# An edge mask loop on TensorE over two groups instead of four, with every one-hot built twice, and the edge loops of all engines aligned to 256 instructions

### What is the reference?

```python
f1 = relu(x[row] @ nb_W[l] + nb_b[l])
f2 = relu(x[col] @ self_W[l] + self_b[l])
h = relu(concatenate([f1, f2], axis=1) @ att1_W[l] + att1_b[l])
log_alpha = (h @ att2_W[l] + att2_b[l])[:, 0]
mask = clip(sigmoid(log_alpha) * (ZETA - GAMMA) + GAMMA, 0.0, 1.0)
rowsum = segment_sum(mask, row, num_segments=n) + 1e-06
d = clip(rowsum ** (-0.5), 0.0, 10.0)
vals = mask * d[row] * d[col]
x = segment_sum(vals[:, None] * x[col], row, num_segments=n)
out = out + x
...
return layernorm(x + out)
```

### Which lines change?

PE's loop of phase A runs over two groups instead of four. The four one-hot buffers become two pairs: `hot_a` is turned, `hot_b` is read by the row sums, and DVE builds both, `hot_a` two groups ahead and `hot_b` one group ahead, at the end of the group. The buffers are released by the turn (`a_tr`) and the row sums (`a_row`). The row terms on PE wait for `a_sum` instead of `a_add`, which stands two instructions later on DVE. In front of the loops of phases A and B, on every engine that has one, the program is padded to a multiple of 256 instructions.

```diff
@@ -199,7 +199,8 @@
             return [sb(f"{name}{h}", shape, dt) for h in range(2)]
 
         onehots = sb("onehots", [PARTS, 4 * U, PARTS], BF16)
-        onehot = [onehots[:, h * U:(h + 1) * U, :] for h in range(4)]
+
+        hot_a, hot_b = ([onehots[:, h * U:(h + 1) * U, :] for h in (first, first + 1)] for first in (0, 2))
         onehot_t = ring("onehot_t", [PARTS, U, PARTS], F32)
         look_t = [onehot_t[c % 2][:, :, :].rearrange("p k m -> p (k m)").bitcast(BF16)
                   [:, c // 2 * U * PARTS:(c // 2 + 1) * U * PARTS]
@@ -209,6 +210,7 @@
         small = ring("small", [PARTS, 8, U], F32)
         mask3 = ring("mask3", [PARTS, U, 3], BF16)
         rows_now = ring("rows_now", [PARTS, U], F32)
+        rows_a, rows_b = rows_now, ring("rows_b", [PARTS, U], F32)
 
 
         g_hot = sb("g_hot", [PARTS, U, PARTS], F32)
@@ -265,7 +267,7 @@
         a_hot, a_tr, a_trc, a_p, a_sum, a_sig, a_m3, a_row = (
             sem("a_hot"), sem("a_tr"), sem("a_trc"), sem("a_p"),
             sem("a_sum"), sem("a_sig"), sem("a_m3"), sem("a_row"))
-        a_ch, a_rows = sem("a_ch"), sem("a_rows")
+        a_ch, a_rows, a_hotb = sem("a_ch"), sem("a_rows"), sem("a_hotb")
         m_rows, m_ch, m_sqrt, m_d, m_y, m_yst = (
             sem("m_rows"), sem("m_ch"), sem("m_sqrt"), sem("m_d"), sem("m_y"), sem("m_yst"))
         g_idx, g_got, g_w, g_o, g_acc = two("g_idx"), two("g_got"), sem("g_w"), sem("g_o"), sem("g_acc")
@@ -360,6 +362,7 @@
                         sp.wait_ge(n_q[h], l * NODE_STEPS + b + 1)
                         sp.dma_start(qx_rows[:, ds((b * 2 + h) * GRP, GRP), 0:HID], q_step[h][:, :, :]).then_inc(n_qst[h], 16)
 
+                sp.addr_align(256)
                 with sp.Fori(0, QUADS) as b:
                     for j in range(3):
                         sp.wait_ge(a_got[j], (l * QUADS + b + 1) * GOT)
@@ -422,6 +426,7 @@
                     pool.wait_ge(n_qst[h], (l + 1) * (16 * NODE_STEPS))
                 pool.wait_ge(n_xst, (l + 1) * 16)
                 pool.sem_inc(pool_go, 1)
+                pool.addr_align(256)
                 with pool.Fori(0, QUADS) as b:
                     for j in range(4):
 
@@ -517,7 +523,7 @@
                     pe.wait_ge(a_hot, l * (GROUPS + 2) + (g + 1))
                     pe.wait_ge(a_trc, l * (GROUPS + 2) + g)
                     for k in range(U):
-                        last = turn(bank_t[:, k, :], onehot[j][:, k, :], ident_b[:, :])
+                        last = turn(bank_t[:, k, :], hot_a[j][:, k, :], ident_b[:, :])
                     last.then_inc(a_tr, 1)
 
                 def row_terms(h, g, *read):
@@ -532,17 +538,19 @@
                     last.then_inc(a_p, 1)
 
                 turn_hot(0, 0)
-                row_terms(0, 0, a_add[2], l * QUADS)
+                row_terms(0, 0, a_sum, l * GROUPS)
                 turn_hot(1, 1)
-                with pe.Fori(0, QUADS) as b:
-                    for j in range(4):
-                        g = b * 4 + j
-                        row_terms((j + 1) % 2, g + 1, a_add[(j + 3) % 4], l * QUADS + (b + (j > 0)))
-                        turn_hot((j + 2) % 4, g + 2)
-                        at = [pe.snap(r, min_val=0, max_val=BLOCKS - 1) for r in blk[j % 2]]
+                pe.addr_align(256)
+                with pe.Fori(0, GROUPS // 2) as b:
+                    for j in range(2):
+                        g = b * 2 + j
+                        row_terms(1 - j, g + 1, a_sum, l * GROUPS + g)
+                        turn_hot(j, g + 2)
+                        at = [pe.snap(r, min_val=0, max_val=BLOCKS - 1) for r in blk[j]]
+                        pe.wait_ge(a_hotb, l * (GROUPS + 1) + (g + 1))
                         pe.wait_ge(a_m3, l * GROUPS + (g + 1))
                         for k in range(U):
-                            last = plus(bank_r[:, ds(at[k] * 4, 3)], onehot[j][:, k, :], mask3[j % 2][:, k, :])
+                            last = plus(bank_r[:, ds(at[k] * 4, 3)], hot_b[j][:, k, :], mask3[j][:, k, :])
                         last.then_inc(a_row, 1)
                 plus(bank_r[:, 0:4], zeros_b[:, 0:PARTS], zeros_b[:, 0:4]).then_inc(m_rows, 1)
 
@@ -644,6 +653,7 @@
 
                 keep_turned(0, 0, 0)
                 keep_turned(1, 1, 0)
+                act.addr_align(256)
                 with act.Fori(0, QUADS) as b:
                     for j in range(4):
                         g = b * 4 + j
@@ -875,19 +886,20 @@
                         dve.wait_ge(n_qst[h], n * 16)
                         v.tensor_copy(q_step[h][:, :, :], both[:, :, HID:2 * HID]).then_inc(n_q[h], 1)
 
-                def build_hot(j, g, used):
-
-                    v.tensor_copy(rows_now[j % 2][:, :], row_lo[:, ds(g * U, U)]).then_inc(a_rows, 1)
-                    dve.wait_ge(a_row, l * (GROUPS + 1) + used)
-                    dve.wait_ge(a_rows, l * (GROUPS + 2) + (g + 1))
+                def build_hot(to, rows, g, n, free, signal):
+
+                    v.tensor_copy(rows[:, :], row_lo[:, ds(g * U, U)]).then_inc(a_rows, 1)
+                    dve.wait_ge(*free)
+                    dve.wait_ge(a_rows, l * (2 * GROUPS + 3) + (n + 1))
                     for k in range(U):
-                        last = v.tensor_scalar(onehot[j][:, k, :], iota_b[:, :], rows_now[j % 2][:, k:k + 1], None,
-                                               ALU.is_equal)
-                    last.then_inc(a_hot, 1)
-
-                build_hot(0, 0, 0)
-                build_hot(1, 1, 0)
+                        last = v.tensor_scalar(to[:, k, :], iota_b[:, :], rows[:, k:k + 1], None, ALU.is_equal)
+                    last.then_inc(signal, 1)
+
+                for g in range(2):
+                    build_hot(hot_a[g], rows_a[g], g, g, (a_tr, l * (GROUPS + 2)), a_hot)
+                build_hot(hot_b[0], rows_b[0], 0, 2, (a_row, l * (GROUPS + 1)), a_hotb)
                 v.memset(acc[:, :, :], 0.0).then_inc(l_end, 1)
+                dve.addr_align(256)
                 with dve.Fori(0, QUADS) as b:
                     for j in range(4):
                         h = j % 2
@@ -895,7 +907,7 @@
                         at = g * U
                         e = Steps(a_ch, (l * GROUPS + g) * 9)
                         sm, m3 = small[h], mask3[h]
-                        build_hot((j + 2) % 4, g + 2, g)
+                        build_hot(hot_a[h], rows_a[h], g + 2, g * 2 + 3, (a_tr, l * (GROUPS + 2) + (g + 1)), a_hot)
                         dve.wait_ge(a_p, l * (GROUPS + 1) + (g + 1))
                         dve.wait_ge(a_got[j], (l * QUADS + (b + 1)) * GOT)
                         v.tensor_tensor(hidden[h][:, :, :], bank_p[h], got[j][:, :, 0:HID], ALU.add).then_inc(a_add[j], 1)
@@ -917,6 +929,8 @@
                         link(v.tensor_tensor(sm[:, 4, :], sm[:, 3, :], m3[:, :, 0], ALU.subtract), e)
                         link(v.tensor_copy(m3[:, :, 1], sm[:, 4, :]), e)
                         v.tensor_tensor(m3[:, :, 2], sm[:, 4, :], m3[:, :, 1], ALU.subtract).then_inc(a_m3, 1)
+                        build_hot(hot_b[1 - h], rows_b[1 - h], g + 1, g * 2 + 4,
+                                  (a_row, l * (GROUPS + 1) + (g + 1)), a_hotb)
 
                 e = Steps(m_ch, l * 7)
                 dve.wait_ge(m_rows, l + 1)
```

### What did one profiled run look like?

One profiled execution on the slowest core, in us unless ns is written; L12 is line 12 of the kernel. 1 busy time (PEld: TensorE's weight loads), 2 busy tenths in 40 slices (PEclk: granted clock), 3 DMA queues, 4 the chain that ended last, 5 costly groups with the idle time before them and its releaser, 6 DMA issues.

```text
span 12736.7 us, 191342 instructions
## 1 busy us (share of the span) xinstructions
PE 6459.8 (51%) x45495; PEld 5645.5 (44%) x45814; DVE 6936.7 (54%) x27777; ACT 2031.6 (16%) x4175; POOL 6047.0 (47%) x6324
## 2 busy tenths in 40 slices
PE   2144444444477764444444467775444444437776
PEld 1143333333466653333333356664333333336665
DVE  8844444444577754444444467764444444447777
ACT  0011111111122231101111122222111111112222
POOL 0056666666433326666666633333666666653332
PEclk6555555555677775555555577776555555557777
DMA  0022222222422232222222332222222222242222
GB/s 16 14 57 58 57 57 57 57 57 57 70 76 76 77 68 58 57 57 57 57 57 57 55 79 75 77 74 62 58 57 57 58 57 57 57 63 77 76 77 69
DMA packets 921874, 778.06 MB, mean 61 GB/s; under 512 B 697300, under 2 KB 700660, under 8 KB 921460
## 3 DMA queue, kind: packets, MB, share of 16 engines
q0 software_dynamic: 199680, 368.45, 12.8%
q1 hardware_dynamic: 722164, 409.31, 11.6%
HBM read 620.19 MB, written 157.08 MB: 61 GB/s over the span
## 4 chain that ended last, share of the span: by engine, by line
another core or an unknown queue 32%; DVE 29%; PE 21%; issue 14%; ACT 1%; DMA 1%; DVEq 1%; POOL 0%; ACTq 0%; SPq 0%; POOLq 0%
PE bank L457 8%; DVE onehots L884 6%; PE bank L561 5%; PE bank L566 5%; DVE hidden L903 3%; DVE small L906 3%; DVE hidden L901 3%; DVE acc L791 2%; DVE acc L792 2%; DVE mask L916 1%; DVE p_all L953 1%; DVE mask L918 1%; DVE small L911 1%; DVE small L913 1%
## 5 line engine op out<-in xcount | busy, mean ns | idle before, releaser
L530 PE MATMUL bank<-p_all,onehot_t 128*128 x10032 | 2301.1, 424 | 2760.7 <-ACT onehot_t L643 1867.7
L530 PEld LDWEIGHTS bank<-p_all,onehot_t 128*128 128x128 f32 x10032 | 2186.4, 330 | 2826.9 <-issue 2826.9
L431 POOL DMA_INDIRECT got<-qx_table,index x2496 | 2431.0, 974 | 1576.6 <-ACT index L658 823.7
L444 POOL DMA_INDIRECT got<-y_table,index x1248 | 1199.2, 961 | 2575.2 <-ACT index L699 2106.7
L884 DVE TENSOR_SCALAR onehots<-iota_b,rows_now 128x128 bf16<-128x128 bf16 x5040 | 899.1, 280 | 2143.0 <-remote 2090.2
L431 POOL DMA_INDIRECT k_hot<-qx_table,index x1248 | 1182.9, 948 | 1137.1 <-ACT index L658 804.5
L643 ACT CAST onehot_t<-bank 128x1024 f32<-128x1024 bf16 x630 | 637.6, 1012 | 5988.8 <-remote 5616.2
L953 DVE SCALAR_TENSOR_TENSOR p_all<-iota_b,col_hi,bank 128x104 f32<-128x104 bf16 x3768 | 964.9, 318 | 1055.3 <-remote 659.5
L457 PE MATMUL bank<-mask,onehots 128*128 128x3 bf16 x4992 | 506.8, 175 | 1903.5 <-issue 1883.8
L431 POOL DMA_INDIRECT g_hot<-qx_table,index x1248 | 1183.0, 948 | 380.5 <-issue 380.5
L457 PEld LDWEIGHTS bank<-mask,onehots 128*128 128x128 bf16 x4992 | 411.3, 113 | 2019.9 <-issue 1991.9
(11 more groups left out here) (156 smaller groups left out, 9169.9 us busy)
## 6 DMA issues: line engine op xcount, KB each, us to landing
p_all<-col_rows SPq DMA_DIRECT2D x474, 256.0 KB
kept_x<-got SPq DMA_DIRECT2D x312, 256.0 KB
k_x<-kept_x SPq DMA_DIRECT2D x312, 256.0 KB
got<-qx_table,index POOLq DMA_INDIRECT x2496
kept_x<-g_hot SPq DMA_DIRECT2D x156, 256.0 KB
p_all<-kept_x SPq DMA_DIRECT2D x156, 256.0 KB
g_hot<-qx_table,index POOLq DMA_INDIRECT x1248
k_hot<-qx_table,index POOLq DMA_INDIRECT x1248
```

The lines of the kernel that those rows point to most:

```text
L431: pool.indirect_dma_start(got[j][:, k, :], None, qx_table, bass.IndirectOffsetOnAxis(ap=index[j][:, k:k + 1], axis=0)).then_inc(a_got[j], 16)
L444: pool.indirect_dma_start(got[j][:, k, 0:HID], None, y_table, bass.IndirectOffsetOnAxis(ap=index[j][:, k:k + 1], axis=0)).then_inc(g_got[j ...
L530: last = mm(bank_p[h][:, k, :], onehot_t[h][:, k, :], p_all[:, ds(ids[k], 1), :].rearrange("p o d -> p (o d)"), start=True, stop=True)
```

### How long did it take before?

| | before |
|---|---|
| median of 3 runs | 12738.67 us (12730.2 to 12756.35) |
| profiled execution | 12738.55 us, span 12736.7 us |
| busy: DVE | 6936.7 us (54%) |
| busy: PE | 6459.8 us (51%) |
| busy: POOL | 6047.0 us (47%) |
| busy: ACT | 2031.6 us (16%) |
| chain that ended last | 32% another core or an unknown queue, 29% DVE, 21% PE, 14% issue |
| mean granted TensorE clock | 0.597 |

### Did it help?

New time over old: 1.0149, so slower.

The changed kernel takes 12929.61 us (median of 8 runs, 12917.63 to 12948.43) against 12742.63 us for the kernel before (8 runs, 12725.61 to 12756.35): a ratio of 1.0149, 95% interval 1.0138 to 1.016. It is 1.5% slower, where I forecast 11090 us.

The account below looks back on a forecast made before the run. The prediction took POOL's gathers to bound phase A once PE's stall was gone: 12738.67 - 1571 (1671 less 100 for restarts) - 80 for alignment in phase B, about 11090 us, range 10750 to 11650.

Parts of the forecast that it names:

- The stall: Phase A, inside PE's row-sum matmuls: PE runs short of instructions in its long body; DVE idles 13.42 us, then POOL 5.57 us.
- two blocks of 256: Instruction fetch for PE's phase A body: instructions come in blocks of 256, and a branch out of the two held stalls.
- the expected descent to POOL's 2098 us per layer: Phase A: 2098 us per layer instead of 2655, so 557 us per layer, 1671 us in all, less 100 us for restarts.
- the one-hot copies would spare DVE its wait for PE: Phase A: with its own copy of the one-hots, DVE no longer waits for PE, having stood idle 13.42 us.
- POOL becomes the limit at 1.26 us per gather: Phase A: 1664 gathers of about 0.96 us plus 0.30 us between two set the pace, 2098 us per layer.
- The second build: Phase A on DVE: building the one-hots twice costs 2.2 us per group, 9 us per body, staying below what POOL needs.
- The alignment: Phase B loops, whose PE body keeps its length: aligning them gains about 80 us, called uncertain.
- The named way to end slower: Phase A: DVE's longer body outgrows its block and takes PE's stall, in 156 bodies; about 13500 us, slower given chance 0.05.

### Why the forecast of a gain was wrong

**The stall was not PE's.** The forecast took the microsecond steps between PE's row-sum matmuls for PE running short of instructions in a long loop body. This step failed. The forecast held that no trace shows the fetch itself; the profile's instruction queues do, and no instruction packet moves in phase A between 800 and 3300 us, before or after. The Trainium skill, Runtime: NRT & Kernel Launch, Instruction fetch mechanics, gives PE a store of 128 KiB, 2048 instructions. A store of that size would hold PE's body of four groups, which is about 350 instructions in the trace; two blocks of 256 would too, if the body lies within two. That a loop's instructions stay there is not stated on that page; the trace shows that none is fetched again inside the loop. The same section is where I had the two blocks of 256 from, and I did not apply its figure for PE.

**Main cause of the missing gain: the gathers.** Once a run of gathers on POOL is some 8 us old, and until some 4 us after its last gather, many steps of PE and DVE take about 0.7 us (PE's register instructions) or 1.2 to 1.4 us (DVE's chain of dependent operations) in place of 0.05 and 0.2 us. With seven of each group's eight gathers left out of phase A, and PE's long body unchanged, PE's slow register instructions are gone (1400 over 0.3 us before, none then; beside its row sums and weighted sums the longest falls from 1580 to 60 ns), and phase A falls from 2617 to 1291 us per layer. That fall holds more than the stalls, because POOL's own work goes with the gathers. The change only handed the slow steps from PE to DVE: PE's slow register instructions go from 1400 to 261, and DVE's slow steps between small mask operations from 2 to 710. ACT's index is late either way, and POOL still waits 1636 us for it in all (1628 us before). So the expected descent to POOL's 2098 us per layer never began; phase A went from 2616.8 to 2654.8 us.

**The rest of the arithmetic.** That the one-hot copies would spare DVE its wait for PE was right in part: the wait ahead of the builds fell from 2143 to 1288 us. It bought nothing, because the wait came back as slow steps in DVE's own chain, and PE's row sums then waited 1328 us for DVE's mask. That POOL becomes the limit at 1.26 us per gather rested on the stall going away; no run had all gathers and no slow steps, so the 2098 us were not tested. The second build, priced at 8 x 280 ns = 2.2 us per group, measured 1.4 us (284 us more DVE work over 208 groups): 280 ns is the time of one operation, and neighbouring ones overlap (5040 of them are 899.1 us busy). The alignment, counted as a gain of 80 us, is a loss of 0.9%.

**Main cause of the measured loss: two halves.** With the second build alone, PE's loop over four groups and no padding, the kernel took 1.0093 of the time before (1.0071 to 1.0115), with phase A of layer one 35.6 us longer. With the padding alone it took 1.0090 (1.0073 to 1.0106) and, on another chip, 1.0095 (1.0078 to 1.0112), and in a pair of profiles two thirds of the loss lay in phase A and a quarter at the entries of the stages. There the engines execute the padding (POOL 167 empty instructions in 7.0 us ahead of its first gather of a layer), and the padded program also fetches more: 74 packets on the main instruction queue instead of 24. The loop over two groups with its two builds, without the padding, took 1.0075 (1.0058 to 1.0092). The parts do not simply add: alone, the second build lengthens phase A of layer one by 35.6 us and the padding by 24 us, on different chips, and the change that has both lengthens it by 38 us.

**Why the second build costs so little.** It adds 284 us of DVE work to phase A of layer one (1159.55 to 1443.24 us busy) but 38 us to its length, padding included: most of it falls into time in which DVE would have stood idle. With seven gathers of eight left out, where DVE is busy for 1099 of 1291 us, the whole change adds 282 us of DVE work and 260.6 us of length.

**The named way to end slower** (DVE's longer body outgrows its block of instructions and takes over the stall that PE loses) came out by its sign and not by its mechanism. DVE did take over the stall, but no block of instructions is outgrown: its body grows from about 150 to about 190 instructions in the trace, the changed kernel shows no fetch in the loop, and the loss is 187 us, not the 760 us that it priced. Its sum was also not its sentence: it spoke of 9 us more in each of 156 bodies and counted 5 us.

What stays open: which part of a gather slows the others (descriptors, data or semaphores). Taking seven gathers away takes all three away. Nor was it tried to break phase A's gathers into shorter runs. Phase B of the kernel before gives a hint: mostly with runs of 8 gathers, none of PE's 8347 register instructions there is over 0.3 us, but 129 of SyncE's 1725 are.

### What carries over to other kernels?

Before a stall is charged to the engine that shows it, look at what the other engines do at that moment: slow steps that share a time, and not a line of the program, point to something outside the engine that shows them. Taking most of the suspected traffic away, with the program left as it is, answers that in one run, if it is read by the slow steps themselves: the time falls also because the work that issues the traffic is gone. Work added to an engine that stands idle is cheap only as long as the idle time lasts: 284 us of DVE work cost 38 us here, and 282 us cost 261 us once the stalls were gone. Padding in front of a loop is executed, so a loop that is entered once per layer pays for it once per layer.

### What did the runs show of the hardware that was not expected?

- Runs of 16 indirect DMAs, 1.25 us apart, slow PE, or DVE's chain of dependent operations, from about 8 us into the run: 1400 of PE's 22,321 register instructions took a median of 0.70 us in place of 0.046 us; with one gather of eight, none was over 0.3 us.
- The steps stick to no engine: PE has them in the kernel before, DVE in the changed one (1.23 and 1.25 us between dependent small operations), and with the padding alone SyncE has more of them (380 slow register instructions against 159 in its partner, while PE's fall from 1394 to 704).
- Padding loops to 256 instructions cost 0.9% here, although no loop of phase A fetched instructions before. The padding is executed: in layer two of the padded kernel POOL spends 7.0 us on it, and ACT 37.4 us (6.6 us in layer one).
